# The last tile's layer-norm roots: a power on GpSimd, and for two of four streams the last Newton step and the normalisation on VectorE

### What is the reference?

```python
def _layernorm(x, axis=-1, eps=1e-05):
    m = jnp.mean(x, axis=axis, keepdims=True)
    v = jnp.var(x, axis=axis, keepdims=True)
    return (x - m) / jnp.sqrt(v + eps)

# feed-forward, h = x:
for blk in range(3):
    y = _qlora_linear(h, q[i0], s[i0], bias[i0], la[i0], lb[i0])
    y = _layernorm(y, ln_gamma[blk], ln_beta[blk])
    y = jax.nn.gelu(y, approximate=False)
    y = _qlora_linear(y, q[i1], s[i1], bias[i1], la[i1], lb[i1])
    h = y + h

# the whole, x of shape (1, 4096, 256):
x = x + _layernorm(attn(_layernorm(x), ...))
x = x + _layernorm(ffn(_layernorm(x), ...))
```

### What was edited?

In the last tile VectorE's seed is replaced by `variance + eps`, which GpSimd raises to the power -0.5. One Newton step is left instead of three. For streams 1 and 3 GpSimd makes that step and `-mean * rstd`, and ScalarE scales, as before. For streams 0 and 2 GpSimd makes the power alone; VectorE makes the Newton step and then scales the rows by `(x - mean) * rstd`. The times in `plan()` for these parts change too, and with them the order.

```diff
-    if t == NT - 1 and name.startswith(("norm", "copy", "sc")):
+    if t == NT - 1 and (name.startswith("copy") or k % 2 and name.startswith(("norm", "sc"))):
         return "ACT"
-    if t == NT - 1 and k % 2 and (name.startswith("rs") or name in ("add_x", "result")):
+    if t == NT - 1 and (name.startswith("rs") or k % 2 and name in ("add_x", "result")):
         return "POOL"
...
-                time = (... else 2.0 if name.startswith("rs") else 0.8) if eng == "POOL" else short if t == NT - 1 else time
+                time = (... else (1.5 if k % 2 else 0.6) if name.startswith("rs") else 0.8) if eng == "POOL" else 0.9 if t == NT - 1 and eng == "DVE" and name.startswith(("norm", "sc")) else short if t == NT - 1 else time
...
 # GpSimd, root(t, k) of the last tile
-                    for n in range(3):
-                        link(k, nc.gpsimd.tensor_scalar(w, r, r, v, ALU.mult, ALU.mult))
-                        link(k, nc.gpsimd.tensor_scalar(r, w, 1.5, r, ALU.add, ALU.mult))
+                    power = nc.gpsimd.tensor_tensor(r, r, minus_half[:, :], ALU.pow)
+                    if k % 2 == 0:
+                        return power
+                    link(k, power)
+                    link(k, nc.gpsimd.tensor_scalar(w, r, r, v, ALU.mult, ALU.mult))
+                    link(k, nc.gpsimd.tensor_scalar(r, w, 1.5, r, ALU.add, ALU.mult))
                     return nc.gpsimd.tensor_scalar(nmr[:, b], mv[:, b, 0], -1.0, r, ALU.mult, ALU.mult)
...
 # VectorE, moments(t, k, src) of the last tile
-                        link(k, nc.vector.tensor_scalar(tmp[:, 1, b], mv[:, b, 1], -0.5, -0.5 * EPS, ALU.mult, ALU.add))
-                        return nc.vector.tensor_scalar(rstd[:, b].bitcast(I32), tmp[:, 1, b].bitcast(I32), -0.5, HALVED_SEED, ALU.mult, ALU.add)
+                        nc.vector.tensor_scalar(tmp[:, 1, b], mv[:, b, 1], -0.5, -0.5 * EPS, ALU.mult, ALU.add)
+                        return nc.vector.tensor_scalar(rstd[:, b], mv[:, b, 1], EPS, None, ALU.add)
...
 # VectorE, root(t, k): the last tile's branch is gone
-                    if t == NT - 1:
-                        r, w, v = rstd[:, b], tmp[:, 0, b], tmp[:, 1, b]
-                        for n in range(3):
-                            link(k, nc.vector.tensor_scalar(w, r, r, v, ALU.mult, ALU.mult))
-                            link(k, nc.vector.tensor_scalar(r, w, 1.5, r, ALU.add, ALU.mult))
-                        return nc.vector.tensor_scalar(nmr[:, b], mv[:, b, 0], -1.0, r, ALU.mult, ALU.mult)
...
+                def refine(s, b):
+                    r, w, v = rstd[:, b], tmp[:, 0, b], tmp[:, 1, b]
+                    link(s, nc.vector.tensor_scalar(w, r, r, v, ALU.mult, ALU.mult))
+                    link(s, nc.vector.tensor_scalar(r, w, 1.5, r, ALU.add, ALU.mult))
...
+                link(0, nc.vector.memset(minus_half[:, :], -0.5))
...
+                    elif t == NT - 1 and name.startswith(("norm", "sc")):
+                        if name == "sc_att":
+                            dve.wait_ge(stored[2 * k // parted(t)], 16 * t)
+                        refine(k, b)
+                        nc.vector.tensor_scalar(y[:, k, :], xt[:, k, :] if name == "norm_x" else normed(name, t, k)[:, 0, :], mv[:, b, 0], rstd[:, b],
+                                                ALU.subtract, ALU.mult).then_inc(dve_ok[k], 1)
```

More of the change, by code:

```diff
@@ L1000, in plan @@
                 chain = (name, t, k)
-                time = (SQUARE_POOL if name.startswith("sq") else ROOT_POOL if t < NT - 1 else 2.0 if name.startswith("rs") else 0.8) if eng == "POOL" else short if t == NT - 1 else time
+                time = (SQUARE_POOL if name.startswith("sq") else ROOT_POOL if t < NT - 1 else (1.5 if k % 2 else 0.6) if name.startswith("rs") else 0.8) if eng == "POOL" else 0.9 if t == NT - 1 and eng == "DVE" and name.startswith(("norm", "sc")) else short if t == NT - 1 else time
                 item((name, t, k), eng, time, found, -1 if eng == "SP" else 1 if deps[0] in STEPS else 2)
@@ L1156, in attend_and_feed @@
         halved = sb("halved", [P, 2 * BLK * NC])
+        minus_half = sb("minus_half", [P, 1])
         S = ctx.enter_context(nc.psum_tensor("S", [P, NS, 2, TT], F32))
```

### What did one profiled run look like?

The page is one execution under the profiler, slowest core; times in us unless marked ns, Lnnn a source line. Parts: engine busy times, 40 slices in busy tenths (PEclk is TensorE's granted clock), DMA queues, the critical chain, the costliest instruction groups (busy, mean ns, idle before and its releaser), DMA issues.

```text
span 1289.3 us, 30421 instructions
## 1 busy us (share of the span) xinstructions
PE 1237.8 (96%) x11653; PEld 550.9 (43%) x11653; DVE 767.8 (60%) x1825; ACT 1108.9 (86%) x1263; POOL 402.8 (31%) x1397
## 2 busy tenths in 40 slices
PE   8999999999999999999999999999999999999866
PEld 6556434444434443444443343333433334333345
DVE  6775226677554664767566554565553575663576
ACT  4665999899999999998999989999998999989533
POOL 3221235333432234223423233231531224231153
PEclk9999999999999999999999999999999999999979
DMA  5985643433422323232322222232422222220000
GB/s 172 312 305 178 181 120 116 122 92 116 124 70 88 103 83 120 89 96 83 107 88 87 64 92 86 67 101 67 134 84 71 66 80 91 70 67 6 22 1 17
DMA packets 68049, 130.13 MB, mean 101 GB/s; under 512 B 14502, under 2 KB 29884, under 8 KB 67900
## 3 DMA queue, kind: packets, MB, share of 16 engines
q1 hardware_dynamic: 63612, 123.88, 30.7%
q10 hardware_dynamic: 4288, 4.26, 1.1%
HBM read 102.94 MB, written 20.97 MB: 96 GB/s over the span
## 4 chain that ended last, share of the span: by engine, by line
PE 72%; DVE 7%; ACT 6%; issue 4%; POOL 1%; DMA 0%; ACTq 0%; DVEq 0%
PE O L1403 32%; PE S L1385 22%; PE F L209 15%; ACT probs L1328 6%; DVE feed_mem L1600 2%; DVE feed_mem L1601 1%; PE F L1454 1%; PE S L1473 1%; DVE stC L1495 1%; DVE feed_mem L1529 0%; DVE feed_mem L1590 0%; DVE tmpC L1513 0%; DVE feed_mem L1599 0%; PE S L1458 0%; PE S L1471 0%
## 5 line engine op out<-in xcount | busy, mean ns | idle before, releaser
L1328 ACT ACTIVATE probs<-S 128x1024 f32<-128x1024 f32 x1056 | 998.6, 1031 | 72.9 <-PE S L1385 53.1
L1403 PE MATMUL O<-probs,vg 128*32 128x512 f32 (+3 forms) x4608 | 523.7, 564 | 0.8 <-DVE o_turned L1552 0.7
L1385 PE MATMUL S<-q_op,k_op 64*128 64x512 f32 (+3 forms) x2304 | 375.7, 421 | 16.7 <-ACT probs L1328 14.8
L1385 PEld LDWEIGHTS S<-q_op,k_op 64*128 64x128 f32 x2304 | 184.8, 185 | 284.8 <-ACT probs L1328 199.8
L1403 PEld LDWEIGHTS O<-probs,vg 128*32 128x32 f32 x4608 | 117.7, 109 | 202.5 <-issue 189.8
L1280 POOL TENSOR_SCALAR tmpC<-mvC 128x2 f32<-128x2 f32 x84 | 19.4, 231 | 460.4 <-DVE rstdC L1505 459.1
L1307 POOL TENSOR_SCALAR_AFFINE_SELECT probs<-probs 128x512 f32<-128x512 f32 (+1 forms) x160 | 97.7, 618 | 179.6 <-ACT probs L1328 179.3
L1529 DVE TENSOR_SCALAR feed_mem<-feed_mem,rstdC,nmrC 128x256 f32<-128x256 f32 x168 | 76.9, 499 | 114.7 <-POOL nmrC L1291 109.7
L1584 DVE TENSOR_TENSOR feed_mem<-F,bffn 128x512 f32<-128x512 f32 x56 | 38.5, 687 | 135.2 <-PE F L209 135.0
L209 PE MATMUL F<-wfT,feed_mem 128*32 128x256 f32 x1792 | 117.5, 380 | 0.5 <-DVE feed_mem L1603 0.4
L1600 DVE SCALAR_TENSOR_TENSOR feed_mem<-feed_mem 128x512 f32<-128x512 f32 x126 | 103.1, 818 | 7.9 <-DVE feed_mem L1590 5.0
(11 more groups left out here) (183 smaller groups left out, 1049.8 us busy)
## 6 DMA issues: line engine op xcount, KB each, us to landing
k_op<-qk_rows SPq DMA_DIRECT2D x256, 256.0 KB, 3.6
qk_rows<-parts SPq DMA_DIRECT2D x32, 512.0 KB, 4.5
q_op<-qk_rows SPq DMA_DIRECT2D x128, 128.0 KB, 2.9
k_op<-qk_rows SPq DMA_DIRECT2D x48, 128.0 KB, 2.6
x_in<-in_L_attn_x ACTq DMA_DIRECT2D x8, 512.0 KB, 5.0
feed_mem<-in_L_attn_x SPq DMA_DIRECT2D x16, 256.0 KB, 3.4
attT<-o_div SPq DMA_DIRECT2D x126, 32.0 KB, 2.1
out<-feed_mem SPq DMA_DIRECT2D x14, 256.0 KB, 2.9
```

The lines of the kernel that those rows point to most:

```text
L1328: nc.scalar.activation(probs[:, n % NP, :, :], S[:, n % NS, :, :], ACT.Exp, scale=SCALE).then_inc(exp_ok, 1)
L1385: last = nc.tensor.matmul(S[:, n % NS, a, at:at + TT - q0], k_op[mine, c % RING, pair, k0:k0 + P], q_op[mine, v % QS, pair, q0:TT], start= ...
L1403: last = nc.tensor.matmul(O[h * STRIP:(h + 1) * STRIP, q0:TT], vg[:, kb, col:col + STRIP], probs[:, n % NP, a, at:at + TT - q0], start=fir ...
```

### How long did it take before?

| | before |
|---|---|
| time, median of 3 | 1291.52 us (1291.45 to 1291.53) |
| profiled execution | 1291.09 us, span 1289.3 us |
| PE busy over the span | 1237.8 us (96%) |
| ACT busy over the span | 1108.9 us (86%) |
| DVE busy over the span | 767.8 us (60%) |
| POOL busy over the span | 402.8 us (31%) |
| first product of the last tile's projection | at 1225.4 us |

### Did it help?

New time over old: 0.9959, so close to no change.

| | before | after |
|---|---|---|
| time, median (6 runs each) | 1291.49 us (1289.57 to 1292.74) | 1285.23 us (1283.95 to 1286.45) |
| profiled execution | 1291.09 us, span 1289.3 us | 1286.06 us, span 1284.0 us |
| last tile, from its first moments to the end of the span | 1226.64 to 1289.3: 62.7 us | 1227.52 to 1284.0: 56.5 us |

The ratio is 0.9959, 95% interval 0.9948 to 0.9969. By the ratio the gain is 5.3 us, with an interval of 4.0 to 6.7 us; the medians are 6.3 us apart and the two profiled last tiles 6.2 us. So the gain is 5 to 6 us, and not known more closely than that. Up to the last tile the two executions have the same order of work and differ by 0.9 us. All that follows is read in the last tile.

The account below looks back on a forecast made before the run. The prediction took VectorE's order of work as the last tile's first bound and root latency as the second. Gross 9 us, less 2 us for GpSimd waits and a part for TensorE, left 6.5 us: 1285.0 us, range 1281.5 to 1289.2 us.

Parts of the forecast that it names:

- VectorE is the first bound of the last tile: Last tile's four streams, behind 1225 us: VectorE fullest, 46.4 of 65 us busy against 41.6 for TensorE.
- A VectorE root shrinks from 2.05 to about 1.05 us: Streams 0 and 2: one linked pair (0.55 us) and the scaling (0.50 us) stay on VectorE, 1.0 us less.
- A power costs 0.6 us and a GpSimd root gets 1.0 us shorter: Streams 1 and 3: one power, estimated at 0.6 us, replaces two pairs of 1.6 us in a 2.8 us root.
- Six VectorE roots at 1.0 and three GpSimd roots at 1.0 add to 9 us: Gross saving of 9 us, summed over the roots on the chain that ended last.
- The way through GpSimd costs 2 us: Streams 0 and 2 wait about 0.8 us with two hops, partly hidden by other streams' moments; 2 us charged.
- TensorE takes over part of the bound: Last tile: TensorE, 41.6 us busy, limits the gain to 6.5 of the 12 x 1.0 us VectorE loses.
- The total of 6.5 us: Gain kept for the whole kernel after the GpSimd wait and TensorE's part of the bound.
- The way it could have come out slower, a power of 2 us that clogs GpSimd's queue (1296 us): 24 powers and twelve steps, some 60 us in one shared queue, about 1296 us; chance of slower 0.06.

### Why the prediction came out right, and which of its terms did not

The forecast was 1285.0 us and the measurement 1285.23 us. The main cause of the gain is that VectorE, which was the first bound of the last tile, lost 9.8 us of its 46.4 us of work there. Two runs show it. The kernel before with one Newton step instead of three in VectorE's roots, and the order of parts that follows from it, gained 3.8 us (1286.85 us). The changed kernel with 9.0 us of unused additions put back on VectorE took 1290.8 us: the whole gain was gone, with 4.7 us of these additions on the chain that ended last. (Half the clock under some products cost the profiled execution 1.6 us more; those with a higher mean clock took 1290.3 to 1290.6 us, and for them the gain was gone too.) The gain has two more conditions, which the forecast didn't see: GpSimd's queue must be short enough to hand the powers back, and once VectorE is relieved, GpSimd's own roots lie on the chain and must be short too.

- **VectorE is the first bound of the last tile.** Right. Relieved of two Newton steps per root it gave 3.8 us (ratio 0.9970, 0.9957 to 0.9982). The scaling moved onto it alone took 1295.4 us, 5.2 us more, though order and clock changed in that run as well.
- **A VectorE root shrinks from 2.05 to about 1.05 us.** Right in the difference, too long at both ends. On the chain before a root took 1.8 to 1.9 us (1230.46 to 1232.26, 1284.12 to 1286.02), and on the chain after the Newton step and the scaling of one stream took 0.89 us (1240.90 to 1241.79), 1.1 us in the last round. The scaling is 0.544 us long where 0.50 was taken. The 12 us of linked time are 9.8 us of busy time. The scaling that ScalarE no longer does for these streams (0.57 us) stood behind two VectorE roots of the chain before; the forecast said that it goes and put it into no sum.
- **A power costs 0.6 us and a GpSimd root gets 1.0 us shorter.** Right: 0.555 us, and the whole root of a stream 1 or 3 went from 2.7 us (1243.35 to 1246.03) to 1.8 us (1228.49 to 1230.25).
- **Six VectorE roots at 1.0 and three GpSimd roots at 1.0 add to 9 us.** This is the step that failed. The savings aren't terms of a sum over the chain before. With the roots of streams 1 and 3 shortened alone the kernel took 1290.7 us, no gain (1.0006, 0.9997 to 1.0015), because VectorE still had 45.7 us to do. With streams 0 and 2 changed alone it took 1290.9 us, no gain either: the old roots of 2.7 us filled GpSimd's queue, and VectorE stood idle 7.4 us for its powers. The chain also moves: after the change it goes through seven GpSimd roots and not three. So the short GpSimd roots are worth nothing by themselves; they let the powers through, and they are short where the relieved VectorE leaves them on the chain.
- **The way through GpSimd costs 2 us.** VectorE stood idle for 2.0 us in front of its Newton steps. But this number holds only with short roots beside it; it was 7.4 us with long ones.
- **TensorE takes over part of the bound.** Right: it is busy for 40.4 us against VectorE's 36.7, and it alone carries the chain from 1248.06 to 1257.52 us. So 9.8 us of work gone are 5 to 6 us of time.
- **The total of 6.5 us.** Nine less two is seven; the last half microsecond for TensorE came from no row. The runs of the changed kernel spread over 2.5 us and the gain is known to about 1.3 us, so the 0.2 us between forecast and measurement are luck. That the total fits although its sum doesn't hold is luck in part, too: the sum counted three GpSimd roots and left out ScalarE's part, and these errors happened to offset.
- **The way it could have come out slower, a power of 2 us that clogs GpSimd's queue (1296 us).** At 0.555 us the case didn't come up. Its mechanism, one GpSimd queue shared by four streams, is the one that took the gain from the kernel with streams 0 and 2 changed alone.

The trace shows GpSimd starting its work in order: at 1276.01 us a variance is ready, and its power starts only at 1276.94, when two additions of 0.72 us ahead of it are through. The Trainium skill (PSUM — Partial Sum Buffer, Engine vs sequencer instructions) calls the queues of ScalarE, VectorE and GpSimd "strict FIFO"; by that rule, what decides a hop's price is the work queued ahead of it, and the trace agrees. The same addition of 128x256 takes 0.72 us on GpSimd and 0.42 us on VectorE here. The Trainium skill (GPSIMD Engine Reference, Engine selection) puts GpSimd at about 2 times slower for operations with two inputs; the ratio in this trace is 1.7.

What isn't settled: the kernel with one Newton step on VectorE also has shorter roots in streams 0 and 2, so how much of its 3.8 us is a freer engine and how much a shorter path was not separated there. Only the run with unused additions on VectorE separates them, and with 4.7 of 6.5 us it speaks for the freer engine. The rest of the gain, 1.4 us by the ratios (whose intervals overlap) and 2.5 us by the last tiles, most likely comes from the shorter GpSimd roots on the chain; no run has them as the only difference. Nor was the share of the new order of parts tried by itself. In the executions that weren't profiled only the mean clock is known, so that some of them had no second fall of the clock is inferred from it.

### What carries over to other kernels?

Where several streams share in-order engines, savings of one part don't add: a shortened part buys time only on the engine that is the bound, and a part moved to a helper engine pays only while the helper's queue stays short. Before splitting a change into halves to see which one works, ask whether one half makes room for the other; here each half alone measured zero and both together 5 to 6 us. To tell a full engine from a long path, fill the relieved engine with unused work that no stream waits for. Then read in the chain how much of the added time is that work: here it was 4.7 of 6.5 us, and part of the rest was TensorE's clock. The same holds for a run that is to raise the clock: look whether the products on the chain got shorter before reading its time.

### What did the runs show of the hardware?

- GpSimd's power of a 128x1 column takes 0.555 us, about as long as two of its simple 128x1 operations (0.27 to 0.37 us each), and replaced two Newton steps of 1.6 us with their links.
- Half the clock costs what the chain has on TensorE at that time. From the first transposition of the rows to the first feed-forward product the chain took 3.26 us at 1.2 GHz in both kernels and 2.02 us in the changed kernel with TensorE kept busy ahead of it, where the granted clock was 1.00.
- Keeping TensorE busy didn't keep the clock. In the kernel before, with 20 unused products ahead of the first transposition, the granted clock was still 0.50 in 1238 to 1240 us. In the changed kernel with 15 it was 1.00 up to 1246 us and then 0.51 in 1246 to 1248; TensorE had been busy for 1.0 of the 3 us before. In the changed kernel without them TensorE was also busy for 1.0 of 3 us (1245 to 1248), and the clock stayed at 1.00.
- Moving 0.54 us of scaling per root from an engine that was free (ScalarE, 24 of 65 us) to the fullest one added 2.7 us to that engine's busy time, and the kernel took 5.2 us more, with another order of parts and with TensorE at half the clock for some 3 us that the kernel before had at the full one.
